# Unmasked attentions with scores computed twice, keys on partitions the second time; local scores stacked on 128 rows

**Profile.** How to read it: one execution, slowest core, us unless ns; L and a number is a source line. 1 busy time by engine, 2 the same in 40 slices (tenths; PEclk the granted TensorE clock), 3 DMA queues, 4 the chain that set the end, 5 groups by cost and what they waited for, 6 DMA issues and landing times.

```text
span 1668.0 us, 32434 instructions
## 1 busy us (share of the span) xinstructions
PE 1237.4 (74%) x12902; PEld 882.6 (53%) x12902; DVE 1085.6 (65%) x2066; ACT 700.0 (42%) x1604; POOL 446.6 (27%) x511
## 2 busy tenths in 40 slices
...
GB/s 245 26 190 110 182 101 114 229 305 333 229 26 14 37 78 79 35 45 30 69 74 49 51 30 24 37 23 15 14 7 7 131 241 146 80 53 61 60 60 36
DMA packets 125268, 153.32 MB, mean 92 GB/s; under 512 B 24960, under 2 KB 110016, under 8 KB 121600
## 3 DMA queue, kind: packets, MB, share of 16 engines
...
## 4 chain that ended last, share of the span: by engine, by line
PE 44%; DVE 30%; issue 6%; ACT 6%; DMA 5%; POOL 5%; SPq 2%; POOLq 0%; DVEq 0%
PE ps L1062 31%; PE ps L1236 6%; DVE ptf L1887 5%; PE ps L1065 4%; DVE st L1925 4%; DMA out<-ptf 3%; ACT big L1534 3%; SPq L930 2%; POOL ptf L1633 1%; POOL ptf L1634 1%; DVE st L1870 1%; ACT ptf L1540 1%; DVE big L1873 1%; DVE vhl L1900 1%; POOL qst L1639 1%
## 5 line engine op out<-in xcount | busy, mean ns | idle before, releaser
L1534 ACT ACTIVATE big<-ps,st 128x128 f32<-128x128 f32 x768 | 208.5, 400 | 98.6 <-DVE st L1927 98.6
L1236 PE MATMUL ps<-ident,big 128*128 128x128 f32 x1024 | 185.2, 343 | 45.7 <-DVE ptf L1887 31.7
L1540 ACT ACTIVATE ptf<-ps 128x1024 f16<-128x1024 f32 x128 | 131.0, 1032 | 168.1 <-PE ps L1236 167.8
L1236 PEld LDWEIGHTS ps<-ident,big 128*128 128x128 f32 x1024 | 154.5, 179 | 65.8 <-DVE ptf L1887 31.0
L1887 DVE TENSOR_TENSOR ptf<-ps,ptf 128x1024 f16<-128x1024 f32 x128 | 154.2, 1214 | 49.7 <-ACT ptf L1540 49.6
L1668 POOL TENSOR_TENSOR rstd<-mv,eps 128x1 f32<-128x1 f32 x64 | 12.5, 195 | 544.3 <-DVE mv L1858 544.3
L1925 DVE TENSOR_REDUCE st<-ps 128x8 f32<-128x1024 f32 x96 | 116.4, 1212 | 29.2 <-PE ps L1062 28.6
L1062 PE MATMUL ps<-experts,ptf 128*128 x312 | 100.6, 384 | 0.0
L1633 POOL TENSOR_TENSOR ptf<-big 128x512 f32<-128x512 f32 x40 | 63.2, 1581 | 127.5 <-DVE big L1734 127.5
L869 POOL DMA_INDIRECT out<-ptf x39 | 60.7, 1557 | 136.1 <-DMA out<-ptf 69.8
L1443 ACT ACTIVATE qst<-ptf 128x1024 f16<-128x1024 f32 x32 | 33.8, 1057 | 136.5 <-POOL ptf L1634 136.5
...
## 6 DMA issues: line engine op xcount, KB each, us to landing
...
```

Source lines behind the costliest of these rows:

```text
L1236: m = pe.transpose(ps_f(u, j // 4, P, (j % 4) * P), big[u][:, c], ident[:])
L1534: m = f(big[u][:, i * P:(i + 1) * P], ps_all[u][:, j * P:(j + 1) * P], ACT.Exp, scale=scale, bias=st32[u][:, 3, i:i + 1])
L1540: S(u, f(pt_h[u][:, 1024 * h:1024 * h + 1024], ps_all[u], ACT.Copy), f"pt{n}h{h}")
```

**Timings so far.**

| | us |
|---|---|
| time, median of 3 runs (lowest to highest) | 1668.99 (1663.14 to 1670.45) |
| the profiled execution: its time | 1669.84 |
| the profiled execution: its span | 1668.0 |
| TensorE busy, products / weight loads | 1237.4 / 882.6 |
| VectorE busy | 1085.6 |
| ScalarE busy | 700.0 |
| GpSimd busy | 446.6 |

**Reference program.**

```python
# layer 0, local
scores = einsum('bhqd,bhkd->bhqk', q, k) * scale
mask = (i[None, :] > i[:, None]) | (i[:, None] - i[None, :] >= WINDOW)
scores = where(mask[None, None], -inf, scores)
probs = softmax(concatenate([scores, sink_col], -1), -1)[..., :-1]
# layer 0, to the context
scores = einsum('bqhd,bkhd->bhqk', q, k) * scale
probs = softmax(scores, axis=-1)
out = einsum('bhqk,bkhd->bqhd', probs, v)
# layer 1
scores = einsum('bsqhd,bthd->bqhst', qh, kh) * scale
probs = softmax(scores, axis=-1)
a_dot = einsum('bqhst,bthd->bsqhd', probs, vh)
# the whole
x = x + L0_attn(layernorm(x));  x = x + L0_xattn(layernorm(x), ctx)
x = x + L0_ffn(layernorm(x));   x = x + L1_attn(layernorm(x))
x = x + L1_xattn(layernorm(x), ctx, ctx);  x = x + L1_ffn(layernorm(x))
```

**Patch.** In the two unmasked attentions the scores are computed as before only for the maxima. The maximum, divided by -16, is written into a free column of the packed queries; the packed keys have 16 in that column. The packed queries are transposed a second time, and a second score product with keys as the stationary operand gives scores with keys on partitions and the maximum already subtracted. One exponential over 128 x 1024 writes float32 probabilities that are the stationary operand of one float32 value product (values are no longer split in two). The transposes of probabilities and their high and low copies go for these two attentions. In the layer 1 attention all four halves of scores and maxima come first, then the second transposes, then the second scores of two halves and their values, twice. Packed queries and keys leave out low times low (that quarter is zero and holds the shift). GpSimd zeroes that quarter for each sequence.

In the local attention the queries lie as high and low parts on 128 rows; a block takes one product of 128 rows (high and low queries with high keys) and one of 64 rows (high queries with low keys) instead of six of 32 rows. The loads of queries and keys become ten transfers for a sequence instead of three, with keys loaded twice. The order strings are new throughout; some buffers share memory (`af`, `aT` of lanes 2 and 3 lie in `ptf`, `lg` and `wt` in `big`, front tables in `xT`).

```diff
+SHIFT = 16.0
...
-        vp_kept = kept("vp_kept", (NSEQ, P, 2, NHX, DHX + 1), H16)
+        vp_kept = kept("vp_kept", (NSEQ, P, NHX, DHX + 1))
...
-                move(qhl[u].bitcast(H16), q_kept[seq(u)].rearrange("p l a h n -> p (l a h n)"), f"q_in{u}")
-                for lo in range(2):
-                    move(khl[u][:, lo, :, 32:160], k_kept[seq(u), :, lo], f"q_in{u}")
+                q, k = q_kept[seq(u)], k_kept[seq(u)]
+                for lo, a in ((0, 0), (0, 1), (1, 0), (1, 1)):
+                    r = slice(32 * (2 * (lo ^ (u % 2)) + a), 32 * (2 * (lo ^ (u % 2)) + a) + 32)
+                    move(q_rows[u][r].rearrange("d v h i m -> d v (h i m)"),
+                         q[:, lo, a].rearrange("(v d) h n -> d v (h n)", v=4), f"q_in{u}")
+                for n in range(4):
+                    a = n % 2
+                    move(k_twice[u][32 * n:32 * n + 32].rearrange("d (v h) t -> d v (h t)", h=2),
+                         k[:, 0, 2 * a:2 * a + 2].rearrange("(v d) h t -> d v (h t)", v=4), f"q_in{u}")
+                for a in range(2):
+                    r = slice(64 * (u % 2) + 32 * a, 64 * (u % 2) + 32 * a + 32)
+                    move(k_low[u // 2][r].rearrange("d (v h) t -> d v (h t)", h=2),
+                         k[:, 1, 2 * a:2 * a + 2].rearrange("(v d) h t -> d v (h t)", v=4), f"q_in{u}")
...
-                qv = [b[u].rearrange("p (a h i m) -> p a h i m", a=2, h=2, i=NBLK) for b in (q_h, q_l)]
+                high = slice(64 * (u % 2), 64 * (u % 2) + 64)
                 for hf in range(2):
                     for i in range(NBLK):
                         for b in range(2):
                             kvl = 2 * pair + b
-                            r = slice(32 * kvl, 32 * kvl + 32)
                             o = ps_f(u, b, 64, hf * 256 + i * 64)
-                            for ab in range(2):
-                                q1, q2 = [v[r, ab, hf, i, :] for v in qv]
-                                k1, k2 = [khl[u][r, lo, ab * 2 + hf, 32 * i:32 * i + 64] for lo in range(2)]
-                                m = add3(o, q1, q2, k1, k2)
+                            q, keys = q_rows[u][:, kvl, hf, i, :], slice(32 * i, 32 * i + 64)
+                            add(o, q, k_twice[u][:, 2 * kvl + hf, keys])
+                            m = add(o, q[high], k_low[u // 2][high, 2 * kvl + hf, keys])
                 S(u, m, f"s0p{pair}")
...
+            def queries_again(u, n):
+                W(f"s{n}m1", u)
+                S(u, pack_transposes(u, 0, qp, 8), f"q{n[0]}rp")
+
+            def shifted1(u, half):
+                W("x10" if half else "qR1", u)
+                for j in range(8):
+                    h = head_at(8 * half + j, 2)
+                    r = slice(64 * (h % 2), 64 * (h % 2) + 64)
+                    c = slice((h // 2) * P, (h // 2 + 1) * P)
+                    m = mm(ps_f(u, j // 4, P, (j % 4) * P), kp[u][r, c], q_again[u][r, c], True, True)
+                S(u, m, f"u1p{half}")
+
             def pv(u, n, tiles, vp):
 
-                nkh, dv = vp[u].shape[2:4]
-                W(f"pt{n}l1", u)
+                nkh, dv = vp[u].shape[1:3]
+                W(f"x{n}1", u)
                 for j in range(16):
-                    c = slice(j * P, (j + 1) * P)
                     h = head_at(j, tiles)
-                    m = mm3(ps_f(u, 0, dv, h * 32), pt_h[u][:, c], pt_l[u][:, c],
-                            vp[u][:, 0, h % nkh, :], vp[u][:, 1, h % nkh, :])
+                    m = mm(ps_f(u, 0, dv, h * 32), big[u][:, j * P:(j + 1) * P], vp[u][:, h % nkh, :], True, True)
...
+            def shifted3(u, sixteen, half):
+                n = "3" + "ab"[sixteen]
+                W(f"x{n}0" if half else "pv3a_out" if sixteen else "qR3", u)
+                for j in range(8):
+                    r, q, k = of_head3(16 * sixteen + head_at(8 * half + j, 4))
+                    m = mm(ps_f(u, j // 4, P, (j % 4) * P), kp[u][r, k], q_again[u][r, q], True, True)
+                S(u, m, f"u{n}p{half}")
...
-            def exps(u, n, h, scale):
-                W(f"s{n}m{h}", u)
-                if n == "0":
-                    k = slice(16 * h, 16 * h + 16)
-                    f(st32[u][:, 1, k], st32[u][:, 1, k], ACT.Exp, scale=scale)
-                    c = slice(1024 * h, 1024 * h + 1024)
-                    m = f(big[u][:, c], big[u][:, c], ACT.Exp, scale=scale)
-                else:
-                    for j in range(8):
-                        i = 8 * h + j
-                        m = f(big[u][:, i * P:(i + 1) * P], ps_all[u][:, j * P:(j + 1) * P], ACT.Exp, scale=scale,
-                              bias=st32[u][:, 3, i:i + 1])
-                S(u, m, f"e{n}{h}")
-
-            def turned_high(u, n, h):
-                W(f"pT{n}{h}", u)
-                S(u, f(pt_h[u][:, 1024 * h:1024 * h + 1024], ps_all[u], ACT.Copy), f"pt{n}h{h}")
+            def exps0(u, h):
+                W(f"s0m{h}", u)
+                k, c = slice(16 * h, 16 * h + 16), slice(1024 * h, 1024 * h + 1024)
+                f(st32[u][:, 1, k], st32[u][:, 1, k], ACT.Exp, scale=SCALE0)
+                S(u, f(big[u][:, c], big[u][:, c], ACT.Exp, scale=SCALE0), f"e0{h}")
+
+            def exps(u, n, h):
+                W(f"u{n}p{h}", u)
+                scale = float(DHX if n == "1" else DHM) ** -0.5
+                S(u, f(big[u][:, 1024 * h:1024 * h + 1024], ps_all[u], ACT.Exp, scale=scale), f"x{n}{h}")
+
+            def turned_high(u, h):
+                W(f"pT0{h}", u)
+                S(u, f(pt_h[u][:, 1024 * h:1024 * h + 1024], ps_all[u], ACT.Copy), f"pt0h{h}")
...
+                if n == 1:
+                    own.mark(pool.memset(fourth(qp[u], NHX, DHX), 0.0))
+                if n == 2:
+                    own.mark(pool.memset(fourth(qp[u], 32, DHM), 0.0))
+                    link(pool.memset(fourth(kp[u][:, 0:256], NHM, DHM), 0.0))
+                    own.mark(pool.memset(fourth(kp[u][:, 0:256], NHM, DHM)[:, :, 0], SHIFT))
...
-            def turned_low(u, n, h):
-                W(f"pt{n}h{h}", u)
+            def turned_low(u, h):
+                W(f"pt0h{h}", u)
                 c = slice(1024 * h, 1024 * h + 1024)
-                S(u, tt(pt_l[u][:, c], ps_all[u], pt_h[u][:, c], ALU.subtract), f"pt{n}l{h}")
+                S(u, tt(pt_l[u][:, c], ps_all[u], pt_h[u][:, c], ALU.subtract), f"pt0l{h}")
...
+            def pack_queries(dst, srcf, dh):
+                d, s = packed(dst, dh), srcf.rearrange("p (h d) -> p h d", d=dh)
+                link(cp(d[:, :, :, 0, :], s[:, :, None, :].to_broadcast([P, DM // dh, 2, dh])))
+                return tt(d[:, :, 0, 1, :], s, d[:, :, 0, 0, :], ALU.subtract)
+
+            def pack_keys(dst, srcf, nh, dh):
+                d, s = packed(dst, dh), srcf.rearrange("p (h d) -> p h d", d=dh)
+                link(cp(d[:, :, 0], s[:, :, None, :].to_broadcast([P, nh, 2, dh])))
+                return tt(d[:, :, 1, 0, :], s, d[:, :, 0, 0, :], ALU.subtract)
...
-                scale = float(DHX if n == "1" else DHM) ** -0.5
-                S(u, ts(st32[u][:, 3, 8 * h:8 * h + 8], m_, -scale, None, ALU.mult), f"s{n}m{h}")
+                if n == "1":
+                    place = qp[u].rearrange("p (t o x) -> p t o x", o=2, x=4 * DHX)[:, :, h, 3 * DHX]
+                else:
+                    place = qp[u].rearrange("p (s t o x) -> p s o t x", s=2, t=4, o=4)
+                    place = place[:, "ab".index(n[1]), 2 * h:2 * h + 2, :, 3 * DHM]
+                    m_ = m_.rearrange("p (o t) -> p o t", o=2)
+                S(u, ts(place, m_, -1.0 / SHIFT, None, ALU.mult), f"s{n}m{h}")
...
-                pack(u, qp[u], ps_f(u, 0, DM), 32, DHM, "hlhl")
-                pack(u, kp[u][:, 0:256], ps_f(u, 0, 64, DM), NHM, DHM, "hhll")
-                pack_values(u, vp3, ps_f(u, 0, 64, DM + 64))
+                mark(pack_queries(qp[u], ps_f(u, 0, DM), DHM))
+                mark(pack_keys(kp[u][:, 0:256], ps_f(u, 0, 64, DM), NHM, DHM))
+                mark(cp(vp3[u][:, :, 0:DHM], ps_f(u, 0, 64, DM + 64).rearrange("p (h d) -> p h d", d=DHM)))
```

More of the change, by code:

```diff
@@ L75 @@
[L75 to L89, removed]
@@ new lines @@
+3:S1b 0:rwT 2:U1b 0:eb 2:pv1 1:tr2 0:tr3 3:R1 1:rl 0:qkv3 2:atr 3:U1a 1:rwT 2:prj 1:eb 3:U1b 0:pk3 3:pv1 2:tr2 0:mem 1:tr3
+2:rl 1:qkv3 0:S3a 3:atr 2:rwT 3:prj 0:S3b 2:eb 1:pk3 0:S4a 0:S4b 1:mem 3:tr2 2:tr3 3:rl 2:qkv3 1:S3a 0:R3 3:rwT 1:S3b 0:U3a
+3:eb 2:pk3 0:U3b 1:S4a 2:mem 3:tr3 0:pv3 1:S4b 3:qkv3 2:S3a 1:R3 0:U4a 2:S3b 1:U3a 3:pk3 0:U4b 1:U3b 2:S4a 3:mem 0:pv4 1:pv3
+2:S4b 3:S3a 1:U4a 0:tr4 2:R3 1:U4b 0:mx1 2:U3a 3:S3b 1:pv4 2:U3b 3:S4a 0:mx2 2:pv3 0:S0a 3:S4b 2:U4a 1:tr4 2:U4b 1:mx1 0:S0b
@@ new lines @@
+3:R3 2:pv4 3:U3a 1:mx2 3:U3b 0:T00 1:S0a 3:pv3 0:T01 1:S0b 3:U4a 2:tr4 0:W0a 3:U4b 2:mx1 0:W0b 3:pv4 1:T00 0:P0 1:T01 2:mx2
+3:tr4 2:S0a 1:W0a 0:tr1 3:mx1 1:W0b 2:S0b 1:P0 2:T00 0:q1 3:mx2 2:T01 3:S0a 0:pk1 2:W0a 0:S1a 1:tr1 3:S0b 2:W0b 1:q1 0:S1b
```

(85 more changed lines are left out.)

247 lines of the change are left out of this document (77 added, 170 removed), and 17 rows, old and new, of the table DONE.

**Predicted.** TensorE, near 735 us of work, was to bound the middle at about 85% busy: 865 us for the stretch, 85 us less, agreeing with 72 us of chain; front and expert part stay. Predicted 1,585 us, range 1,515 to 1,645.

**Outcome.** Slower: a run takes 12.6% more time than it did.

| | before | after |
|---|---|---|
| time, median, us (lowest to highest) | 1668.68 (1663.14 to 1670.45) | 1878.28 (1876.09 to 1880.26) |
| ratio to before, 95% interval | | 1.1262 [1.1232, 1.1292] |
| busy: TensorE / VectorE / ScalarE, us | 1237.4 / 1085.6 / 700.0 | 1542.9 / 950.1 / 529.0 |

The kernel became 209.6 us slower, where 85 us of gain were forecast. VectorE lost 135.5 us and ScalarE 171 us of work, but TensorE gained 305.5 us.

The account below looks back on a forecast made before the run.

Parts of the forecast that it names:

- Value products: Middle, TensorE: 2304 half-precision ones, 67 us, become 768 float32 ones, weight load alone 0.19 us each, 146 us in all.
- Local scores: Middle, TensorE: a third as many products on 128 rows, without row tiles side by side; nothing counted for them.
- becomes the bound of the stage: Middle, 320 to 1270 us: TensorE stays near 735 us, about 85% busy instead of 77%; stretch 865 us.
- Scores computed twice, one exponential for a half, no turned probabilities: Unmasked attentions: TensorE minus 137 us transposes, plus 48 second scores, about 16 query transposes; VectorE loses 116 us, ScalarE more.
- A lane's chain: Each lane's serial chain in the middle: 26 us shorter a sequence, less about 8: 18 us, 72 over four sequences.
- The way it could end slower: Middle: float32 value products and second scores add some 60 us to TensorE, idle share stays 23%; about 1,700 us; slower 0.10.

**Why the prediction was wrong.**

The main cause of the slowdown is the float32 value product. With the value products alone put back to half precision, three for each head as before but without low parts of probabilities and values, the changed kernel took 1639.6 us instead of 1878.3; TensorE's time for them fell by 235 us, from 303.1 to 67.9, and the whole by 239. One float32 product for each head added beside the half-precision ones, its result read by nobody, cost 292 us. The second cause is the local score products on 128 rows: with those of 32 rows put back alone, the kernel took 1760.9 us. With both put back it took 1532.1 us, 8% under the kernel before.

- Value products: *"768 float32 ones whose weight load alone takes 0.19 us, 146 in all"*. This is the step that failed. The trace shows a float32 product as two instructions, 1536 here, each with its weight load; the changed kernel spent 303 us, 157 more than the sum had. The price of one, 0.19 us, was nearly right (303.1 us over 1536 are 0.197); their count was half of what it is. It could have been seen before: the output projection of the local attention makes 16 float32 products for a sequence, 128 for the 8 sequences of two lanes, and the page of before counts 256 on `wo` and `xall` (first line below the list). The Trainium skill says on its page "FP8 and Floating Point Precision", in "TensorE Precision Notes", that true float32 takes four passes through the array; the trace agrees that it takes more than one, and shows two instructions for each product.
- Local scores: a third as many products without row tiles side by side, *"I count nothing for them"*. Wrong by 93 us of TensorE time, 87.7 to 180.6 us with the mask. Products of 32 rows, six on one row tile and six on the next in turn, ran 17 ns apart (96 in 1.65 us); products of 128 and of 64 rows in turn ran 130 to 170 ns apart. The six products of 32 rows put back alone took 82 us off TensorE's time for the local scores and 117 us off the whole. What holds the new products apart was not isolated. The Trainium skill states on the page "TensorE: Matmul & The Clock Gate", in "Part 3: Packing small matmuls", that a weight load overlaps running products only where the row group differs. The trace of before does not agree: its half-precision value products use all 128 rows, each has a weight load of 99 ns on average (second line below), and still 48 of them took 1.36 us, 28 ns each. Nor are the 64 moving columns the reason: half-precision transposes with 128 of them, on all 128 rows, took 0.62 us for eight at a granted clock of 1.00 (third line). What is left to suspect is the turn of 128 and 64 rows, which no run tried.
- TensorE *"becomes the bound of the stage"*, about 85% busy. Right: in the middle it was busy 1056 of 1220 us, 87%. So TensorE's extra work came through nearly one to one: 235 us of value products taken off gave 239 us, and with the local scores put back its work in the middle fell by 125 us (the rest of the products ran faster too, at a granted clock of 0.68 instead of 0.65) and the time by 117.
- Scores computed twice, one exponential for a half, no turned probabilities: right in kind: VectorE lost 135.5 and ScalarE 171 us, float32 transposes fell from 185.2 to 45.3 us of TensorE time, and the second scores and second query transposes cost about 60 and 28 us against 48 and 16 forecast. This part alone leaves the kernel at 1532 us with half-precision values and no low parts; the forecast of 1585 had charged it 79 us for float32 values. The new order also makes TensorE wait once, for 50.2 us, for GpSimd at the start of the middle, which the forecast did not have; no run puts that back alone.
- A lane's chain: 72 us shorter, with 8 us a sequence for turning queries and for float32 value products. The value products alone took 19 us a sequence (303.1 over 16) instead of 4 (67.0 over 16), so that this sum was too good by the same error, and its agreement with the sum by TensorE's work proved nothing.
- The way it could end slower was named, float32 value products and second scores filling TensorE, but sized at some 60 us of more work and 1700 us; TensorE's work rose by 305.5 us, and its idle share in the middle fell from 23% to 13%.

The lines of the trace behind two of these readings, two of before and one of after:

```profile
L1062 PE MATMUL ps<-wo,xall 128*128 128x256 f32 x256 | 58.8, 389 | 0.4 <-ACT xall L1545 0.4
...
L1062 PEld LDWEIGHTS ps<-vp,ptf 128*128 128x128 f16 x2304 | 64.2, 99 | 39.5 <-DVE ptf L1887 36.8
```

```profile
600.79 0.62 PE L1286 MATMUL ps<-identb,vhl 128*128 128x128 f16 x8
```

The granted clock made it worse. The middle had 0.76 before (320 to 1320 us) and 0.65 after (320 to 1540 us): the output projection of the local attention, not changed, took 115.6 us of TensorE before and 125.1 after. Most float32 value products fell into stretches at the lower level: the 32 instructions for 16 heads took 3.74 us at a granted clock of 1.00 and 7.00 us at 0.50; of the 48 such groups 31 ran wholly at 0.50 and one wholly at 1.00, and 303.1 us over 48 is 6.3 us on average. At the faster pace throughout they would take 48 x 3.74 = 180 us, an estimate, still 113 more than in half precision. What lowers the clock in these stretches was not isolated; with both costs put back the middle had 0.75.
